# Values and out projection by halves of the queries, with the order of a pair's work written anew

## The chip, the cores and the metric

The kernel runs on one NeuronCore of a Trainium2 chip. The metric is the device time of one execution in microseconds. TensorE multiplies (its weight loads are listed apart, as PEld), VectorE (DVE), ScalarE (ACT) and GpSimd (POOL) do the elementwise work, and SyncE (SP) issues the transfers. Each engine works through its own list of instructions in the order in which they are written, and waits at semaphores for the others.

## The reference

A layer of attention and a mixture of experts over x of shape (16, 512, 256), fp32:

```python
x = x + _layernorm(_L0_attn_ref(_layernorm(x), Wq, Wk, Wv, Wo))   # 8 query heads, 4 key/value heads of 128, causal
x = x + _layernorm(_L0_ffn_ref(_layernorm(x), ...))               # shared MLP + top 2 of 8 experts
```

Inside `_L0_attn_ref`: q, k and v projections, rotary embedding of q and k, `softmax(q k^T * scale)` under a causal mask of 512 x 512, times v, and the out projection with Wo. Two query heads share one key/value head.

## The kernel before

The change lies in the attention phase (the first 1,415 us of the span); the shared MLP, the routing and the experts follow it. Attention loops over 16 batches and in each over four pairs p = 0 to 3; a pair is the two query heads that share a key/value head. The first and the last batch are written out, the 14 between are a loop.

Every fp32 operand of a matmul is split in a high and a low part of type fp32r, and each product takes three passes (high x high, high x low, low x high). So each result that is to be multiplied again is copied from PSUM twice: the high part by ScalarE (`*_high`, line 491), the low part, the rest, by VectorE (`*_low`, line 659), or for keys and queries by GpSimd (`kq_low`, line 871).

Keys and queries are cut in tiles of 128. The scores of a pair are made in five units (`UNITS`): unit 0 is the last query tile (tile 3) of head 0, unit 1 that of head 1, units 2 and 3 hold tiles 2 and 0 of head 0 and of head 1, unit 4 holds tile 1 of both heads. Only keys up to the query's own tile are computed. A unit passes through:

- `scores` (TensorE, line 343, and the mask, line 345) into one of two PSUM banks `s_ps`
- `row_max` (VectorE, line 665), `exponentials` (ScalarE, line 498), `inverse` (VectorE, line 673), `normalise` (ScalarE, line 507)
- `transposes` (TensorE, line 355) into the single bank `t_ps`, which is copied to pT by `pT_high` (ScalarE) and `pT_low` (VectorE) before the next unit's transposes may start
- `values` (TensorE, line 369) of one head: for each of the four key tiles j, three matmuls over the queries from tile j on (512, 384, 256, 128 columns) into the single bank `o_ps`; then `oT_high`, `oT_low`
- `out_projection` (TensorE, line 382) of one head: all four query tiles, three matmuls of 256 columns each, added up over the four pairs in the two banks `y_ps`

The work is staggered by hand. While the scores of pair p are made, TensorE does units 3 and 4's transposes, the values and the out projections of the pair before, and `project` makes keys (j = 0) and two queries (j = 1, 2) of the pair after. These pass through `rotate` (VectorE, lines 697 and 698), two half swaps by SP's DMAs (lines 256 and 257), `add_products` (GpSimd, line 865), `kq_high` (ScalarE) and `kq_low` (GpSimd). Scores of unit 0 wait for the first two of the three, those of unit 1 for all.

Some pairs carry more: in pair 0 the four value projections of the batch (`project_v`, line 327, then `v_high`, `v_low`) and `ln_statistics` of the next; in pair 1 the layer norm of the batch before: `y_statistics` (VectorE, lines 722 and 727), `inverse_std` (GpSimd), `y_apply` (ScalarE, line 544, writes yn), for which the first out projection of pair 1 waits, as it overwrites `y_ps`, and `add_residual`; in pair 2 `x2_statistics`, `ln_apply` and the transposes of the next batch's input (line 306, `xT_high`, `xT_low`); in pair 3 `x2_apply`, its transposes (line 394), `copy_xn2T` (VectorE, line 746) and the router's matmuls (line 405), which wait for that copy.

The order of a pair's work on each engine is that of the calls in the four `work` functions. Nothing else sets it: no planner, no priorities.

Of the kernel before, what the change touches and what calls it, by code (L numbers as in the profile page):

```python
# [14 lines left out]
P = 128  # L15
# [33 lines left out]
PIECES = sum(len(u) for u in UNITS)  # L49
PIECE0 = tuple(sum(len(u) for u in UNITS[:n]) for n in range(NU))  # L50

# [23 lines left out]
def attention_phase(nc, x, wq, wk, wv, wo, router_wT, rope_tables, masks, x1, xn2, xs, logits):  # L75
# [7 lines left out]
    with ExitStack() as ctx:  # L83
# [139 lines left out]

        def piece(b, p, u, n):

            return (b * NP + p) * PIECES + PIECE0[u] + n + 1
# [72 lines left out]
        def _(pe):  # L299
# [58 lines left out]
            def values(b, p, h):  # L358

                n = b * NH + 2 * p + h  # L360
                pair = b * NP + p
                pe.wait_ge(pT_lo, (pair + 1) * PIECES - 1 + h)
                if p == 0:

                    pe.wait_ge(ring_free, ring_base(b) + RING_V + NT)
                wait_if_any(pe, oT_lo, n)
                for j in range(NT):
                    for m, (a, c) in enumerate(PASSES):
                        mm = pe.matmul(o_ps[:, j * P:T], v_s[:, a, j, p * D:(p + 1) * D], pT[:, c, h, j, j * P:T],  # L369
                                       start=(j == 0 and m == 0), stop=(j == NT - 1 and m == 2))  # L370
                mm.then_inc(o_full, 1)

            def out_projection(b, p, h):

                n = b * NH + 2 * p + h
                pe.wait_ge(oT_lo, n + 1)
                if p == 0 and h == 0:

                    wait_if_any(pe, yn_ready, b)
                for i in range(NT):  # L380
                    for m, (a, c) in enumerate(PASSES):
                        mm = pe.matmul(y_ps[i // 2][:, (i % 2) * C:(i % 2 + 1) * C],  # L382
                                       oT[:, a, h, i * P:(i + 1) * P], wo_s[:, c, 2 * p + h, :],
                                       start=(p == 0 and h == 0 and m == 0 and i % 2 == 0),
                                       stop=(p == NP - 1 and h == 1 and m == 2), skip_group_check=True)
# [24 lines left out]
            def work(b, first, last):  # L410
                router = RING_ROUTER_LAST if last else RING_ROUTER
                for p in range(NP):
# [18 lines left out]
                    project(0)  # L431

                    scores(b, p, 1)
                    if before:
                        transposes(pb, pp, 4)
                    project(1)
                    if before:
                        values(pb, pp, 0)

                    scores(b, p, 2)  # L440
# [4 lines left out]

                    scores(b, p, 3)
                    transposes(b, p, 1)
# [3 lines left out]
                    if p == 3 and not first:  # L451
                        out_projection(pb, pp, 1)
                        transpose_xn2(b - 1, ring_base(b) + router, RING_START + router)
                    project_values(1)

                    scores(b, p, 4)
                    if p == 2 and not last:
                        transpose_xn(b + 1, ring_unit(b, RING_XT)[0], lambda k: ring_unit(0, RING_XT + k)[1])
                    transposes(b, p, 2)
                    project_values(2)  # L460
                    if before and (p < 3 or first):
# [27 lines left out]
        def _(act):  # L489
# [21 lines left out]
            def pT_high(b, p, u):  # L511
                g = b * (NP * NU) + p * NU + u
                if u < 2:

                    wait_if_any(act, o_full, (b * NP + p) * 2 - 1 + u)
# [6 lines left out]
            def oT_high(b, p, h):  # L522
                n = b * NH + 2 * p + h
# [3 lines left out]
                high_part(oT[:, HI, h, :], o_ps[:]).then_inc(oT_hi, 1)  # L527
# [47 lines left out]
            def work(b, first, last):  # L575
                for p in range(NP):
# [15 lines left out]
                    if before:  # L592
                        pT_high(pb, pp, 4)
                    exponentials(b, p, 1)
                    normalise(b, p, 0)
                    if p == 2 and not last:
                        ln_apply(b + 1, (0,))
                    if before:
                        oT_high(pb, pp, 0)
                    if p == 2 and not last:  # L600
                        ln_apply(b + 1, (1,))
                    if p == 3 and not first:
                        x2_apply(b - 1, (0, 1))
                    normalise(b, p, 1)
                    exponentials(b, p, 2)
                    kq_next(0)
                    if p == 3 and not first:
                        x2_apply(b - 1, (2, 3))
                    pT_high(b, p, 0)
                    if p == 1 and not first:  # L610
                        y_apply(b - 1, (0, 1))
                    if before:
                        oT_high(pb, pp, 1)
                    if p == 2 and not last:
                        ln_apply(b + 1, (2, 3))
                    if p == 1 and not first:
                        y_apply(b - 1, (2, 3))
                    normalise(b, p, 2)
                    pT_high(b, p, 1)
                    exponentials(b, p, 3)  # L620
                    kq_next(1)
                    normalise(b, p, 3)
                    v_next(0)
# [4 lines left out]
                    pT_high(b, p, 2)  # L628
# [28 lines left out]
        def _(dve):  # L657
# [26 lines left out]
            def oT_low(b, p, h):  # L684
                n = b * NH + 2 * p + h
                dve.wait_ge(oT_hi, n + 1)
                low_part(oT[:, LO, h, :], o_ps[:], oT[:, HI, h, :]).then_inc(oT_lo, 1)
# [68 lines left out]
            def work(b, first, last):  # L756
                router = RING_ROUTER_LAST if last else RING_ROUTER
                for p in range(NP):
# [13 lines left out]
                    if before:  # L772
                        pT_low(pb, pp, 3)
                    rotate_next(0)
                    row_max(b, p, 1)
                    inverse(b, p, 0)
                    if before:
                        pT_low(pb, pp, 4)
                    if p == 1 and not first:
                        y_statistics(b - 1)  # L780
                    inverse(b, p, 1)
                    if before:
                        oT_low(pb, pp, 0)
                    row_max(b, p, 2)
                    rotate_next(1)
                    if p == 0 and not last:
                        ln_statistics(b + 1)
                    if p == 2 and not first:
                        x2_statistics(b - 1, (0, 1))
                    inverse(b, p, 2)  # L790
                    pT_low(b, p, 0)
                    rotate_next(2)
                    if before:
                        oT_low(pb, pp, 1)
                    row_max(b, p, 3)
                    if p == 2 and not first:
                        x2_statistics(b - 1, (2, 3))
                    pT_low(b, p, 1)
                    inverse(b, p, 3)
                    v_next(0)  # L800
                    v_next(1)
                    if p == 3 and not first:
                        copy_xn2T(ring_base(b) + router, RING_START + router)
# [1175 lines left out]
```

## Time and profile before

| | us |
|---|---|
| Median of three runs | 2447.46 (2446.85 to 2449.19) |
| The profiled execution | 2446.93 |
| Its span, first to last instruction | 2445.4 |
| TensorE busy in the span | 2253.8 (92%) |
| ScalarE, VectorE, GpSimd busy | 1444.1, 1430.2, 944.8 |

A row in order of time gives the start, the length and what was run; "x12" are instructions of one kind merged. Records of neighbouring matmuls overlap, as they are pipelined, so the price of a matmul is the distance between starts and not its length. The bracket says how long the engine had been idle and who ended it. PEclk 1.00 is the full 2.4 GHz.

### The profile page before, as it was taken

To read this page: it belongs to the slowest core of one execution; us is meant where nothing else is said; L and a number is where in the kernel's file an instruction comes from. 1 tells how busy PE (TensorE), PEld (TensorE's weight loads), DVE (VectorE), ACT (ScalarE), POOL (GpSimd) and SP (SyncE) were. 2 spreads that over 40 slices of the span, in tenths; PEclk is the share of its full clock that TensorE was granted. 3 is DMA by queue.
4 is the path that set the end of the run, shared out by engine and by line. 5 is a ranking of instruction groups with operands and counts; after the bars stand their busy time and mean duration, and the time that the engine had idled before them with its cause. 6 is when DMAs were issued, how large, how long until landed. Compare 5 with 4: busy or idle time off the path is not lost. (4 is left out here: it accounts for less than half of the span.)

```text
span 2445.4 us, 46810 instructions
## 1 busy us (share of the span) xinstructions
PE 2253.8 (92%) x13826; PEld 1932.1 (79%) x13827; DVE 1430.2 (58%) x3456; ACT 1444.1 (59%) x3613; POOL 944.8 (39%) x987
## 2 busy tenths in 40 slices
PE   5779999999999999999999859699999999899996
PEld 4668888888888888888888747588878888788885
DVE  5457777677677767776766637433334444356664
ACT  4557777777777777777777733333345555444443
POOL 3234444444444444444443300666400000166673
PEclk9889999999999999999999979999999999999998
DMA  5632222222222222222222221644233333345553
GB/s 158 218 114 74 54 59 64 73 56 56 69 73 56 56 73 59 58 59 74 54 56 61 52 89 35 207 159 148 82 100 103 103 103 103 115 126 144 136 154 76
DMA packets 180645, 226.45 MB, mean 93 GB/s; under 512 B 20081, under 2 KB 141426, under 8 KB 180594
## 3 DMA queue, kind: packets, MB, share of 16 engines
q1 hardware_dynamic: 157554, 175.45, 25.5%
q0 software_dynamic: 23040, 50.35, 7.9%
q8 instruction: 28, 0.46, 0.1%
q14 instruction: 23, 0.19, 0.0%
HBM read 89.93 MB, written 85.46 MB: 72 GB/s over the span
## 5 line engine op out<-in xcount | busy, mean ns | idle before, releaser
L871 POOL TENSOR_TENSOR kq<-roped,kq 128x512 fp32r<-128x512 f32 x192 | 247.4, 1289 | 383.3 <-ACT kq L491 383.3
L985 PE MATMUL sh_h_ps<-sh_xT,shared_w_split 128*128 128x512 f32 x1536 | 381.5, 399 | 6.3 <-DVE sh_xT L1043 6.0
L865 POOL TENSOR_TENSOR roped<-rope_c,wq_in 128x512 f32<-128x512 f32 x192 | 248.0, 1292 | 279.2 <-DMA wq_in<-rope_s 228.3
L343 PE MATMUL s_ps<-kq 128*128 128x512 f32 (+3 forms) x1536 | 328.7, 337 | 28.0 <-POOL kq L871 28.0
L985 PEld LDWEIGHTS sh_h_ps<-sh_xT,shared_w_split 128*128 128x128 f32 x1536 | 286.5, 192 | 68.2 <-issue 6.7
L659 DVE TENSOR_TENSOR pT<-t_ps,pT 128x512 fp32r<-128x512 f32 (+3 forms) x512 | 230.5, 481 | 152.5 <-ACT pT L491 151.5
L498 ACT ACTIVATE probs<-s_ps,neg_max 128x512 f32<-128x512 f32 (+3 forms) x512 | 268.3, 533 | 85.9 <-DVE neg_max L665 83.4
L369 PEld LDWEIGHTS o_ps<-pT,v_split 128*128 128x128 f32 x1536 | 245.2, 190 | 53.1 <-DVE pT L659 17.3
L343 PEld LDWEIGHTS s_ps<-kq 128*128 128x128 f32 x1536 | 240.0, 193 | 52.5 <-issue 37.2
L369 PE MATMUL o_ps<-pT,v_split 128*128 128x512 f32 (+3 forms) x1536 | 269.4, 324 | 4.4 <-DVE pT L659 2.4
L491 ACT ACTIVATE pT<-t_ps 128x512 fp32r<-128x512 f32 (+3 forms) x512 | 202.0, 435 | 110.5 <-PE t_ps L355 108.9
L507 ACT ACTIVATE probs<-probs,row_inv 128x512 f32<-128x512 f32 (+3 forms) x512 | 265.4, 559 | 2.4 <-DVE row_inv L673 2.0
L665 DVE TENSOR_REDUCE neg_max<-s_ps 128x1 f32<-128x512 f32 (+3 forms) x512 | 230.6, 481 | 27.0 <-PE s_ps L345 26.0
L998 PE MATMUL sh_y_ps<-shared_w_split,sh_h_split 128*128 128x256 f32 x1536 | 211.6, 288 | 35.8 <-DVE sh_h_split L1059 35.7
L998 PEld LDWEIGHTS sh_y_ps<-shared_w_split,sh_h_split 128*128 128x128 f32 x1536 | 200.6, 193 | 55.6 <-DVE sh_h_split L1059 43.8
L355 PE MATMUL t_ps<-mask_in,probs 128*128 128x128 f32 x1280 | 198.2, 278 | 39.2 <-DVE pT L659 38.6
L1053 DVE TENSOR_TENSOR sh_hidden<-sh_h_ps,sh_gate 128x512 f32<-128x512 f32 x128 | 88.4, 690 | 222.2 <-PE sh_h_ps L985 180.9
L382 PE MATMUL y_ps<-wo_split,oT 128*128 128x256 f32 x1536 | 212.6, 290 | 5.8 <-ACT yn L544 5.8
L1521 PE MATMUL e_h_ps<-w_split,e_xT 128*128 x816 | 214.4, 398 | 0.6 <-DVE e_xT L1619 0.6
L316 PE MATMUL ring<-xnT,wq_split 128*128 128x512 f32 x768 | 209.7, 408 | 0.0
L382 PEld LDWEIGHTS y_ps<-wo_split,oT 128*128 128x128 f32 x1536 | 197.1, 194 | 11.8 <-issue 8.9
L1031 ACT ACTIVATE sh_h_split<-sh_hidden 128x512 fp32r<-128x512 f32 x128 | 80.9, 632 | 185.7 <-DVE sh_hidden L1053 185.7
(158 smaller groups left out, 3810.2 us busy)
## 6 DMA issues: line engine op xcount, KB each, us to landing
wq_in<-rope_s SPq DMA_DIRECT2D x384, 128.0 KB, 2.4
expert_rows<-filler SPq DMA_DIRECT2D x136, 128.0 KB, 1.9
e_x<-expert_rows SPq DMA_DIRECT2D x136, 128.0 KB, 2.0
expert_results<-e_y SPq DMA_DIRECT2D x136, 128.0 KB, 1.7
x_in<-_attn_hidden_states_dram SPq DMA_DIRECT2D x16, 512.0 KB, 3.9
x_res<-_attn_hidden_states_dram SPq DMA_DIRECT2D x16, 512.0 KB, 5.5
out_dram<-yn SPq DMA_DIRECT2D x16, 512.0 KB, 3.5
xn<-wkv_in SPq DMA_DIRECT2D x16, 512.0 KB, 3.5
```

Source lines behind the costliest of these rows:

```text
L343: pe.matmul(bank[:, c0:c0 + keys], kq[:, p % 2, 1 + h, a, i * P:(i + 1) * P], kq[:, p % 2, 0, c, 0:keys], start=(n == 0), stop=False)
L369: mm = pe.matmul(o_ps[:, j * P:T], v_s[:, a, j, p * D:(p + 1) * D], pT[:, c, h, j, j * P:T], start=(j == 0 and m == 0), stop=(j == NT - 1 ...
L382: mm = pe.matmul(y_ps[i // 2][:, (i % 2) * C:(i % 2 + 1) * C], oT[:, a, h, i * P:(i + 1) * P], wo_s[:, c, 2 * p + h, :], start=(p == 0 and ...
L498: ex = act.activation(probs[:, u, c0:c0 + keys], s_ps[(p * NU + u) % 2][:, c0:c0 + keys], ACT.Exp, bias=neg_max[:, u, n:n + 1], accum_out= ...
L507: nm = act.activation(probs[:, u, c0:c0 + keys], probs[:, u, c0:c0 + keys], ACT.Copy, scale=row_inv[:, u, n:n + 1])
L659: return dve.tensor_tensor(out, in_, high.bitcast(F32), ALU.subtract)
L665: mx = dve.tensor_reduce(neg_max[:, u, n:n + 1], s_ps[(p * NU + u) % 2][:, c0:c0 + (i + 1) * P], AX_X, ALU.max, negate=True)
L865: pool.tensor_tensor(roped[:, r, :], rope_c[:, r, :], rope_swapped[:, r, :], ALU.add).then_inc(rope_sum, 1)
L871: pool.tensor_tensor(kq[:, parity, j, LO, :], roped[:, r, :], kq[:, parity, j, HI, :].bitcast(F32), ALU.subtract).then_inc(kq_lo, 1)
L985: mm = pe.matmul(bank[:], w[:, a, k, m * P:(m + 1) * P], xT[:, c, k, :], start=(n == 0), stop=(n == 3 * KC - 1))
L998: mm = pe.matmul(y_ps[i // 2][:, (i % 2) * C:(i % 2 + 1) * C], h_s[:, m % 2, a, i * P:(i + 1) * P], w3_s[:, c, m, :], start=(m == 0 and n ...
L1521: mm = pe.matmul(h_ps[r % 2], xT[:, r % 2, a, k, :], w12_s[:, bass.ds(e, 1), c, k, :].rearrange("p e n -> p (e n)"), start=(m == 0), stop= ...
```

## The change

Four things.

1. `values` is called for a half of the queries of both heads (k), no longer for one head with all queries. Half 0 is query tiles 2 and 3 (`HALF_TILE`), half 1 tiles 0 and 1. Half 0 takes four key tiles: 512, 512, 512 and 256 columns; half 1 two: 512 and 256. `o_ps` holds head 0's 256 queries and then head 1's. Where a key tile serves only the second query tile of the half, the output and the moving operand have two runs of 128 columns.
2. `values` of half 0 waits only for units 0 to 3 of pT (`HALF_PIECES`), half 1 for all. `pT_high` waits for the old readers at units 0 and 2 (before 0 and 1).
3. `oT_high`, `oT_low` and `out_projection` work on the same halves; an out projection covers two query tiles of both heads, again 24 matmuls a pair.
4. The order of the calls is new on TensorE, ScalarE, VectorE and GpSimd. SP's is as before.

```diff
+HALF_TILE = (2, 0)
+HALF_PIECES = (PIECE0[4], PIECES)
...
+        def by_head(bank):
+            return bank[:].rearrange("p (h t) -> p h t", h=2)
+        def half_of(turned, part, k):
+            return turned[:, part, :, HALF_TILE[k] * P:(HALF_TILE[k] + 2) * P]
...
-                pe.wait_ge(pT_lo, (pair + 1) * PIECES - 1 + h)
+                pe.wait_ge(pT_lo, pair * PIECES + HALF_PIECES[k])
...
-                for j in range(NT):
+                for j in range(last_key + 1):
+                    q0 = max(j - first_tile, 0) * P
                     for m, (a, c) in enumerate(PASSES):
-                        mm = pe.matmul(o_ps[:, j * P:T], v_s[:, a, j, p * D:(p + 1) * D], pT[:, c, h, j, j * P:T],
+                        mm = pe.matmul(by_head(o_ps)[:, :, q0:2 * P], v_s[:, a, j, p * D:(p + 1) * D],
+                                       pT[:, c, :, j, first_tile * P + q0:(first_tile + 2) * P],
...
-                for i in range(NT):
+                for i in range(HALF_TILE[k], HALF_TILE[k] + 2):
+                    for h in range(2):
...
-                high_part(oT[:, HI, h, :], o_ps[:]).then_inc(oT_hi, 1)
+                high_part(half_of(oT, HI, k), by_head(o_ps)).then_inc(oT_hi, 1)
```

The order on TensorE (prev is the pair before; what stands in brackets is done in that pair alone):

```
before: scores 0, transposes prev 3, project 0, scores 1, transposes prev 4, project 1, values prev 0,
        scores 2, transposes 0, project 2, values prev 1, scores 3, transposes 1, [p=0 project_v 0], out prev 0,
        [p=3 out prev 1, transpose_xn2], [p=0 project_v 1], scores 4, [p=2 transpose_xn], transposes 2,
        [p=0 project_v 2], [p<3 out prev 1], [p=0 project_v 3], [p=3 route]
after:  scores 0, transposes prev 3, project 0, scores 1, project 1, transposes prev 4, values prev 0,
        scores 2, transposes 0, project 2, values prev 1, transposes 1, scores 3, [p=0 project_v 0], out prev 0,
        [p=3 transpose_xn2], [p=0 project_v 1], transposes 2, scores 4, [p=2 transpose_xn],
        [p=0 project_v 2], out prev 1, [p=0 project_v 3], [p=3 route]
```

On ScalarE after: pT_high prev 3, exponentials 0, normalise 0, exponentials 1, normalise 1, [p=2 ln_apply 0], pT_high prev 4, [p=2 ln_apply 1], oT_high prev 0, kq_high 0, [p=3 x2_apply 0 1], pT_high 0, exponentials 2, [p=1 y_apply 0 1], [p=3 x2_apply 2 3], oT_high prev 1, normalise 2, [p=1 y_apply 2 3], [p=2 ln_apply 2 3], pT_high 1, kq_high 1, exponentials 3, [p=0 v_high 0], pT_high 2, normalise 3, [p=0 v_high 1], [p=2 xT_high], exponentials 4, [p=0 v_high 2], kq_high 2, [p=0 v_high 3], normalise 4.

On VectorE after: row_max 0, pT_low prev 3, inverse 0, rotate 0, row_max 1, [p=1 y_statistics], rotate 1, inverse 1, pT_low prev 4, oT_low prev 0, row_max 2, pT_low 0, rotate 2, inverse 2, oT_low prev 1, [p=2 x2_statistics 0 1], pT_low 1, row_max 3, [p=0 ln_statistics], [p=2 x2_statistics 2 3], inverse 3, [p=0 v_low 0], pT_low 2, [p=3 copy_xn2T], [p=0 v_low 1], row_max 4, [p=2 xT_low], [p=0 v_low 2], inverse 4, [p=0 v_low 3], [p=3 keep_logits].

On GpSimd after: add_products 0, [p=1 inverse_std of y], add_products 1, kq_low 0, kq_low 1, [p=0 inverse_std of the next batch], add_products 2, [p=2 inverse_std of x2], kq_low 2, [p=1 add_residual]; before, each add_products was followed by its kq_low, and inverse_std of y stood first.

## Rows read from the trace of the kernel before

**Rows 1.** The page: busy time of each engine; one group of section 5.

```profile
PE 2253.8 (92%) x13826; PEld 1932.1 (79%) x13827; DVE 1430.2 (58%) x3456; ACT 1444.1 (59%) x3613; POOL 944.8 (39%) x987
...
L871 POOL TENSOR_TENSOR kq<-roped,kq 128x512 fp32r<-128x512 f32 x192 | 247.4, 1289 | 383.3 <-ACT kq L491 383.3
```

**Rows 2.** Stretches of one batch: length, each engine's busy time, granted clock, DMA.

```profile
586.09:604.47 18.38, 17.98 (x119) 15.40 (x118) 14.10 (x36) 14.80 (x40) 7.41 (x10) 1.00 0.20 43
...
sum 84.14, PE 81.85 PEld 69.91 DVE 59.49 ACT 63.56 POOL 37.73; mean PE 20.46 PEld 17.48 DVE 14.87 ACT 15.89 POOL 9.43
```

**Rows 3.** TensorE's waits, 576:996 (five batches): us in total, times, longest us.

```profile
PE s_ps L343 <- POOL kq L871: 5.8, 10, 0.9
...
PE t_ps L355 <- DVE pT L659: 3.0, 8, 0.5
...
PE y_ps L382 <- ACT yn L544: 2.0, 5, 0.4
```

**Rows 4.** Order of time, TensorE: start us, us, what, idle before it.

```profile
579.14 1.55 PE L327 MATMUL ring<-wv_split,xnT 128*128 128x512 f32 x6
...
580.53 0.51 PE L343 MATMUL s_ps<-kq 128*128 128x256 f32 x3
...
613.77 1.63 PE L316 MATMUL ring<-xnT,wq_split 128*128 128x512 f32 x6
...
615.24 2.04 PE L369 MATMUL o_ps<-pT,v_split 128*128 128x512 f32 x12
...
617.12 0.74 PE L343 MATMUL s_ps<-kq 128*128 128x384 f32 x3
...
618.17 0.61 PE L355 MATMUL t_ps<-mask_in,probs 128*128 128x128 f32 x4
...
618.54 1.67 PE L382 MATMUL y_ps<-wo_split,oT 128*128 128x256 f32 x12
...
620.04 0.52 PE L343 MATMUL s_ps<-kq 128*128 128x256 f32 x3
...
620.95 1.04 PE L306 MATMUL ring<-mask_in,xn 128*128 128x128 f32 x8
```

**Rows 5.** Order of time, VectorE, in the first part of pair 1.

```profile
588.98 0.69 DVE L697 TENSOR_TENSOR rope_s<-ring,tables 128x512 f32<-128x512 f32 x1
...
590.19 0.68 DVE L665 TENSOR_REDUCE neg_max<-s_ps 128x1 f32<-128x512 f32 x1
...
590.86 0.73 DVE L659 TENSOR_TENSOR pT<-t_ps,pT 128x256 fp32r<-128x256 f32 x2
...
591.51 1.41 DVE L722 BATCH_NORM_STATS2 y_stats<-y_ps 128x6 f32<-128x256 f32 x4
...
593.32 0.13 DVE L673 RECIPROCAL row_inv<-row_sum 128x1 f32<-128x1 f32 x1
```

**Rows 6.** Order of time, ScalarE, in pair 1.

```profile
590.11 0.66 ACT L491 ACTIVATE pT<-t_ps 128x256 fp32r<-128x256 f32 x2 [1.09 <-PE t_ps L355]
...
598.52 0.60 ACT L491 ACTIVATE oT<-o_ps 128x512 fp32r<-128x512 f32 x1
...
599.00 1.04 ACT L544 ACTIVATE yn<-y_ps,y_shift,y_rstd 128x256 f32<-128x256 f32 x2
...
599.90 0.93 ACT L507 ACTIVATE probs<-probs,row_inv 128x384 f32<-128x384 f32 x2
...
600.70 0.62 ACT L491 ACTIVATE pT<-t_ps 128x512 fp32r<-128x512 f32 x1
...
601.17 0.61 ACT L498 ACTIVATE probs<-s_ps,neg_max 128x384 f32<-128x384 f32 x1
...
602.08 0.67 ACT L491 ACTIVATE kq<-roped 128x512 fp32r<-128x512 f32 x1
```

**Rows 7.** Order of time, TensorE, where it waits for yn in pair 1.

```profile
599.17 0.61 PE L355 MATMUL t_ps<-mask_in,probs 128*128 128x128 f32 x4
...
600.18 1.67 PE L382 MATMUL y_ps<-wo_split,oT 128*128 128x256 f32 x12 [0.40 <-ACT yn L544]
```

More of the change, by code:

```diff
@@ L433, in work @@
                     scores(b, p, 1)
+                    project(1)
                     if before:
                         transposes(pb, pp, 4)
-                    project(1)
-                    if before:
                         values(pb, pp, 0)
@@ L444, in work @@
                         values(pb, pp, 1)
+                    transposes(b, p, 1)
                     scores(b, p, 3)
-                    transposes(b, p, 1)
                     project_values(0)
@@ L458, in work @@
                         transpose_xn(b + 1, ring_unit(b, RING_XT)[0], lambda k: ring_unit(0, RING_XT + k)[1])
-                    transposes(b, p, 2)
                     project_values(2)
-                    if before and (p < 3 or first):
+                    if before:
                         out_projection(pb, pp, 1)
@@ L591, in work @@
                     exponentials(b, p, 0)
-                    if before:
-                        pT_high(pb, pp, 4)
+                    normalise(b, p, 0)
                     exponentials(b, p, 1)
-                    normalise(b, p, 0)
+                    normalise(b, p, 1)
                     if p == 2 and not last:
@@ L773, in work @@
                         pT_low(pb, pp, 3)
+                    inverse(b, p, 0)
                     rotate_next(0)
                     row_max(b, p, 1)
-                    inverse(b, p, 0)
+                    if p == 1 and not first:
+                        y_statistics(b - 1)
+                    rotate_next(1)
+                    inverse(b, p, 1)
                     if before:
                         pT_low(pb, pp, 4)
[L779 to L782, printed above, removed]
                         oT_low(pb, pp, 0)
                     row_max(b, p, 2)
-                    rotate_next(1)
+                    pT_low(b, p, 0)
+                    rotate_next(2)
+                    inverse(b, p, 2)
+                    if before:
+                        oT_low(pb, pp, 1)
+                    if p == 2 and not first:
+                        x2_statistics(b - 1, (0, 1))
+                    pT_low(b, p, 1)
+                    row_max(b, p, 3)
                     if p == 0 and not last:
@@ L788, in work @@
                     if p == 2 and not first:
[L789 to L796, printed above, removed]
                         x2_statistics(b - 1, (2, 3))
-                    pT_low(b, p, 1)
                     inverse(b, p, 3)
                     v_next(0)
-                    v_next(1)
+                    pT_low(b, p, 2)
                     if p == 3 and not first:
                         copy_xn2T(ring_base(b) + router, RING_START + router)
+                    v_next(1)
                     row_max(b, p, 4)
@@ L807, in work @@
                             xT_low(b + 1, k, ring[(RING_START + RING_XT + k) % 2])
-                    pT_low(b, p, 2)
                     v_next(2)
```

83 lines of the change are left out of this document (47 added, 36 removed).

## The prediction

> **What bounds the kernel now.** I read the page first, then the busy time pair by pair, then the waits of five equal batches, and last the order of time inside one batch. TensorE is busy 92% of the span [rows 1]. In one steady batch (four pairs, 84.1 us) it is busy 81.85 us, ScalarE 63.6, VectorE 59.5, at a granted clock of 1.00 (2.4 GHz) [rows 2]. So TensorE's order is the bound, and the waits that count are those in which TensorE itself stands still. In 420 us they are few: 5.8 us for the low part of the next pair's keys and queries from GpSimd, 3.0 for the low part of transposed probabilities (pT), 2.0 for yn [rows 3]: 10.8 us, 2.2 a batch, in five places. As late starts they are more: the out projection that shows 0.40 us of idle time starts 1.01 after four transposes that need 0.37, so it is 0.64 late [rows 7]; some 0.2 of every wait hides in the record of the matmul before. With 0.2 for each of the five, 3.1 us a batch (an estimate). That is all that a new order can win; the rest must come from cheaper matmuls. And what it can lose is bounded by nothing but the other three queues, which run in a fixed order.
>
> I write Sn for scores of unit n, Tn for its transposes, V0/V1 for the two values calls, O0/O1 for the out projections, P for a projection of the next pair.
>
> **Values.** TensorE's prices, start to next start [rows 4]: six 512-column matmuls 1.39 us, so 0.232 each; twelve 256-column ones 1.50 with the first 0.08 late behind transposes, so 0.118 each. A V of before (three each of 512, 384, 256 and 128 columns) 1.88, two of them 3.76 a pair. Now V0 is nine of 512 and three of 256: 9 x 0.232 + 3 x 0.118 = 2.44; V1 three and three: 1.05. Together 3.49: 0.27 less, though the columns are the same 7,680: six narrow matmuls fewer, which cost far more than their columns. I take it as it stands, 1.1 a batch; ends 0.20 and 0.36 a pair (the prices read 0.01 off either way, and a 512 behind a narrow one perhaps late before and not now). The out projections have the same 24 matmuls. The copies on ScalarE and VectorE keep 512 elements and change only their pattern: nothing, since pT's four-run writes cost what plain ones do (the two-piece low part of pT takes 0.73 us, the row maximum of a plain 512 0.68 [rows 5]); ends 0 and 0.1 us for each of the four copies, and where TensorE waits for one that would be the wait's own length.
>
> In three of V0's twelve matmuls and three of V1's six (the 256-column ones) the output now has two runs of 128 columns with a gap. No matmul of rows 4 writes so. A bound from rows: if these six took double, 6 x 0.118 = 0.7 us a pair. I take nothing, since the runs are long and the matmul still delivers 256 columns one after another. The Trainium skill, "PSUM — Partial Sum Buffer", section "Specifications (TRN2)", says that any non-contiguous pattern slows matmuls significantly. By that rule the values step would be a loss of 0.4 a pair instead of a gain; no run here shows a gapped output yet.
>
> **The order.** The real question is who is late for whom. I walked the new order through pair 1 with starts from the rows (0 = its first scores). Unit costs of TensorE: S0, S1 0.77 (3 x 0.232 and a mask of 0.07); T 0.37; P 1.47 behind transposes, else 1.39; S2, S3 1.05; O 1.50 or 1.42; S4 0.9 [rows 4]. TensorE wants T0 at 0.77 + 0.37 + 1.47 + 0.77 + 1.39 + 0.37 + 2.52 + 1.05 = 8.7.
> T0 needs pT_low(4), which needs pT_high(4), and that stands on ScalarE now behind normalise(1). normalise(1) needs inverse(1), which stands on VectorE behind rotate_next(1), and in pair 1 behind y_statistics too. Before, T4's copies came ahead of all of that. Chain from the old start of row_max(1), 4.1 (590.19 in a pair that began at 586.09) [rows 2, 5]: rotate 0 and inverse(0) stand ahead as before, 0.2 later, so 4.3; row maximum and inverse(1) 0.67; y_statistics 1.81; rotation 1.21 (two operations); normalise(1) 0.65; pT_high to start of pT_low 0.75 and pT_low 0.73 [rows 5, 6]; hand-overs 0.2. Sum 10.3. **T0 of pair 1: 1.6 late.** Without y_statistics the same chain ends at 8.5: in pairs 0 and 3 just in time. In pair 2 ln_apply(0) stands in it (0.45) and both engines start behind, T0 0.4 late.
> **O0 of pair 1** waits for yn, that is for y_apply(2,3). It is 0.64 late before. Now from the end of V1: oT_high starts 0.28 later and takes 0.48, normalise(2) 0.80, y_apply(2,3) 0.90 and the last write, 0.14 more [rows 6, 7]; 2.7 in all with a hand-over; TensorE has T1 and S3, 1.5. 1.2 late.
> **T2 of pair 2** needs pT_low(1), on ScalarE behind oT_high(1), normalise(2), ln_apply(2,3): 0.28 + 0.48 + 0.80 + 0.95 + 0.61 + 0.69 + 0.13 = 3.9 after V1; TensorE has T1, S3, O0 = 2.9. 1.0 late.
> **S1 of pairs 2 and 3** needs the low keys of the last head. In pair 1, from the end of V1: y_apply to 2.6, both copies of unit 1 1.2, row_max(3) 0.7, exponentials(3) 0.95, so ScalarE is free at 5.4; T2 starts at 2.7 + 1.5 = 4.2. Counted from T2: pT_high(2) from +1.2, pT_low(2) to +2.7, row_max(4) 0.66, exponentials(4) 0.91, kq_high 0.67, kq_low 1.29 [rows 1, 6]: +6.3; TensorE has T2, S4, O1, S0, T3, P, 5.4. 0.9 late in pair 2; 0.6 in pair 3 (transpose_xn adds 0.8 on either side). Before, both are late too: 5.8 us in ten idle spells [rows 3].
> **The router of pair 3** waits for copy_xn2T, now on VectorE behind pT_low(2): T2 + 1.7, + 0.7, + 1.25 for two copies (as two parts of a rotation), + 0.2 = 3.9; TensorE has T2, S4, O1 = 2.8. 1.1 late, nothing before.
> Gone: the waits of T3 and T1 in pair 3 (3.0 us in five batches [rows 3]); from T2 to T3 TensorE now has 3.5 us of other work and from T0 to T1 2.9, where a chain through both copies needs 2.1 to 2.4 (0.65 to the copy on ScalarE, 0.6 to 0.75 to that on VectorE, 0.7 and 0.13 [rows 5, 6]). The other queues: SP's swaps keep their order, and wait on rotations that come earlier; GpSimd forms the second sum ahead of the first low part, which moves one operation of 1.29 us and which no S0 waits for, since kq_high(1) comes later than both: taken at nothing, ends -0.3 and +0.3 a batch. The granted clock: idle spells of up to 0.9 us stand in a batch at 1.00 [rows 2, 3], and none of the new ones is over 1.6, so taken at nothing; at the lower level of 1.2 GHz a matmul would take twice as long.
>
> Sum of lateness in a batch: 1.6 + 0.4 + 1.2 + 1.0 + 0.9 + 0.6 + 1.1 = 6.8 against 3.1: +3.7. Values -1.1. **+2.6 us a batch**, for some 15 of 16 batches (the first has no y work, the last no next pair): +39 us. The profiled execution took 2446.9 us, 0.5 under the median of 2447.5; the sum on the median: 2486. Seven places, each good to 0.3 us, make the batch uncertain by 2 us, the kernel by 30.
>
> **Rivals.**
> (a) Faster: the three queues catch up. The waits that hang on a lag carried from pair to pair (S1 twice, T0 of pair 2, the router: 3.0 us) don't come, because ScalarE, 76% busy in a batch, has caught up by exponentials(3). Then 3.8 of lateness against 3.1, less 1.1: -0.4 us a batch, 2441. It decides at 4.2 us of lateness a batch (3.1 + 1.1): below that the change is faster. If even pair 1 kept only its old lateness, 3.1, values alone count: -18 us, 2429; with no lateness at all 2447 - 16 x 4.2 = 2380, the floor. For it: ScalarE has room, and my walk adds up small hand-overs. Against it: the chains in pairs 1 and 2 begin from TensorE's own last step, so they repeat whatever the lag.
> (b) The PSUM pattern costs double: 0.7 us a pair, 64 pairs, +45 us on the forecast: 2531. Against it: runs of 128. "PSUM — Partial Sum Buffer" of the Trainium skill, in the section named above, stands on its side.
> (c) No change: lateness as in (a) plus one of the four, 2447.
> (d) The lateness is more than counted (y_statistics also delays the rotation of the second query head, thus the swap, the sum and S1): 0.3 in each of three places more, 2500.
>
> **How the numbers follow.** Forecast with (d) as its upper part 0.62, its own range 2455 to 2510; (a) 0.25; (b) 0.05; (c) 0.08. This kernel's measurement can tell about 0.2% (5 us) from no change. Faster 0.26, same 0.08, slower 0.66. The range 2430 to 2510 leaves out (b) and the lower part of (a).
>
> **What would show it.** TensorE's waits by line: t_ps <- pT_low up from 3.0 to about 15 us in five batches, y_ps <- yn from 2.0 to 5, s_ps <- kq not below 5, a new wait of the router's matmuls for wq_in. V0 and V1 together 3.5 us. Pair 1 near 20 us instead of 18.4, pair 3 shorter than 22.6. It is wrong if T0 of pair 1 starts under 9 us after the pair's first scores, or if the period stays under 83.9 us; the values step is wrong if two-run matmuls are spaced over 0.13 us.

## The result, and the profile after

The change makes the kernel slower: 2479.51 us (median of four runs, 2475.17 to 2484.36) against 2447.18 for the kernel before on the same chip; ratio 1.0128, 95% interval 1.0113 to 1.0143. The forecast was 2486. The profiled execution took 2484.36 us with a span of 2482.8, 37.4 longer than before. The page of the kernel after, busy time of each engine:

```profile
PE 2247.3 (91%) x13441; PEld 1912.9 (77%) x13443; DVE 1446.4 (58%) x3456; ACT 1444.7 (58%) x3613; POOL 942.2 (38%) x987
```

TensorE has 385 matmuls fewer than in [rows 1] and is busy 6.5 us less, yet the span is longer. The page cannot say why; the stretches of one batch can. Kernel after, busy time by stretch (stretch, length, then PE, PEld, DVE, ACT and POOL busy, granted clock, DMA share, GB/s). The first row is pair 0 of an earlier batch, the others are pairs 0 to 3 of one batch:

```profile
228.84:254.66 25.82, 25.82 (x138) 21.44 (x138) 15.60 (x40) 15.03 (x41) 9.24 (x10) 0.88 0.14 30
580.75:603.72 22.97, 22.97 (x138) 19.49 (x138) 15.81 (x42) 15.38 (x41) 9.24 (x10) 1.00 0.16 34
603.72:624.11 20.39, 17.76 (x113) 15.07 (x112) 15.04 (x38) 14.90 (x38) 9.18 (x10) 1.00 0.18 39
624.11:644.80 20.69, 18.94 (x122) 15.80 (x121) 14.74 (x40) 16.44 (x43) 11.30 (x10) 1.00 0.34 89
644.80:666.39 21.59, 20.57 (x138) 17.52 (x137) 14.84 (x34) 16.66 (x47) 7.83 (x7) 1.00 0.32 85
```

The same view of the kernel before, pairs 0, 2 and 3 (pair 1, 18.38, is in [rows 2]):

```profile
562.41:586.09 23.68, 23.65 (x145) 20.08 (x145) 16.20 (x43) 15.98 (x42) 10.19 (x11) 1.00 0.15 33
604.47:623.70 19.23, 18.92 (x129) 16.15 (x127) 14.13 (x39) 15.80 (x41) 10.38 (x10) 1.00 0.36 95
623.70:646.31 22.61, 21.06 (x145) 18.03 (x143) 14.88 (x35) 16.75 (x48) 9.75 (x9) 1.00 0.30 81
```

Pair by pair: -0.71, +2.01, +1.46, -1.02. The period, from the first scores of one batch to those of the next, goes from 83.90 to 85.64 us. (The 84.14 of [rows 2] is 0.24 longer, as its first stretch begins that much earlier, in the router's matmuls of the batch before.) So two pairs gain and two lose more. Beside that stands the first row: the same 138 matmuls of pair 0 take 25.82 us in place of 22.97 with no idle time, at a mean clock of 0.88. That is a second loss, of another kind.

Where it loses at full clock, the waits say. Kernel after, TensorE's waits, 580 to 1000 (us in total, times, longest us); they answer to [rows 3]:

```profile
PE t_ps L364 <- DVE pT L671: 13.2, 15, 1.6
PE y_ps L396 <- ACT yn L556: 5.2, 5, 1.0
PE s_ps L352 <- POOL kq L882: 5.1, 10, 0.7
PE ring L419 <- DVE wq_in L758: 3.1, 4, 0.8
```

Together they are 26.6 us in place of 10.8. The transposes' wait grew from 3.0 to 13.2, that for yn from 2.0 to 5.2, that for the low keys hardly moved, and the router's (3.1) is new. The longest is T0 of pair 1. Kernel after, order of time on TensorE in pair 1 (start us, us, what, idle before it):

```profile
603.72 0.86 PE L352 MATMUL s_ps<-kq 128*128 128x512 f32 x3
...
608.91 2.70 PE L381 MATMUL o_ps<-pT,v_split 128*128 128x512 f32 x12
611.45 0.69 PE L352 MATMUL s_ps<-kq 128*128 128x384 f32 x3
...
614.22 0.65 PE L364 MATMUL t_ps<-mask_in,probs 128*128 128x128 f32 x4 [1.59 <-DVE pT L671]
...
616.09 1.22 PE L381 MATMUL o_ps<-pT,v_split 128*128 128x512 f32 x6
617.14 0.60 PE L364 MATMUL t_ps<-mask_in,probs 128*128 128x128 f32 x4
...
619.79 1.67 PE L396 MATMUL y_ps<-wo_split,oT 128*128 128x256 f32 x12 [1.04 <-ACT yn L556]
```

and the same stretch on VectorE, where the cause stands:

```profile
608.25 0.68 DVE L677 TENSOR_REDUCE neg_max<-s_ps 128x1 f32<-128x512 f32 x1
608.85 1.42 DVE L734 BATCH_NORM_STATS2 y_stats<-y_ps 128x6 f32<-128x256 f32 x4
...
611.84 0.15 DVE L685 RECIPROCAL row_inv<-row_sum 128x1 f32<-128x1 f32 x1
613.33 0.76 DVE L671 TENSOR_TENSOR pT<-t_ps,pT 128x256 fp32r<-128x256 f32 x2 [1.33 <-ACT pT L503]
```

Between the row maximum of unit 1 and the reciprocal of its row sum (`inverse`) VectorE spends 3.0 us on the statistics of y and a rotation; then normalise(1), pT_high(4) (both on ScalarE) and pT_low(4) follow, and T0 starts at 10.5 in the pair. This is the chain of the prediction, which put it at 10.3.

### The profile page after: what moved, and what is told of

Its sections match the earlier page's. It is cut to its first block and busy times, and to the rows that moved or that the text cites. A ratio compares the mean times of both kernels' runs of the same rounds, so it can differ in the third digit from the quotient of the medians.

```text
span 2482.8 us, 46027 instructions
## 1 busy us (share of the span) xinstructions
PE 2247.3 (91%) x13441; PEld 1912.9 (77%) x13443; DVE 1446.4 (58%) x3456; ACT 1444.7 (58%) x3613; POOL 942.2 (38%) x987
## 5 line engine op out<-in xcount | busy, mean ns | idle before, releaser
L352 PE MATMUL s_ps<-kq 128*128 128x512 f32 (+3 forms) x1536 | 339.7, 345 | 26.2 <-POOL kq L882 26.2
L381 PE MATMUL o_ps<-pT,v_split 128*128 128x512 f32 (+1 forms) x1152 | 252.2, 363 | 1.5 <-DVE oT L671 1.5
L381 PEld LDWEIGHTS o_ps<-pT,v_split 128*128 128x128 f32 x1152 | 203.7, 189 | 42.7 <-issue 1.9
L364 PEld LDWEIGHTS t_ps<-mask_in,probs 128*128 128x128 f32 x1280 | 148.0, 144 | 86.6 <-issue 52.0
```

What stands on the lines that cost most here:

```text
L352: pe.matmul(bank[:, c0:c0 + keys], kq[:, p % 2, 1 + h, a, i * P:(i + 1) * P], kq[:, p % 2, 0, c, 0:keys], start=(n == 0), stop=False)
L364: mm = pe.transpose(t_ps[:, c:c + P], probs[:, u, c:c + P], ident)
L381: mm = pe.matmul(by_head(o_ps)[:, :, q0:2 * P], v_s[:, a, j, p * D:(p + 1) * D], pT[:, c, :, j, first_tile * P + q0:(first_tile + 2) * P], ...
```

## The experiments

All kernels were timed in three or more rounds beside the kernel before on the same chip. They ran in three groups, in which that kernel took 2444.35, 2443.59 and 2446.45 us.

**Only the halves, every order as before.** Items 1 to 3 of the change without item 4:

```diff
 (values, oT_high, oT_low, out_projection and the waits as after)
-scores 0, project 0, scores 1, project 1, transposes prev 4, values prev 0, ...
+scores 0, project 0, scores 1, transposes prev 4, project 1, values prev 0, ...   (the four orders of before)
```

> The kernel before with the values and out projections by halves, and every order of calls as it was. Theory (the values step is a gain, the new order the loss): TensorE's late starts stay at about 3.1 us a batch, values get cheaper by 0.27 to 0.4 us a pair, so 1.1 to 1.6 us a batch: 2447 - 16 x 1.1 to 1.6 = 2421 to 2430 us. Rival (the halves themselves cost, by the output in two runs or because a half of both heads is needed later than a whole head): 2445 us or more, with 256-column values matmuls spaced over 0.13 us or a new wait at values or out projection. The granted clock in pair 0 stays 1.00 by the theory that low stretches come with the wait before the router, since that wait is not there.

Measured 2456.17 us, ratio 1.0040 (1.0029 to 1.0052): slower, where a gain of some 20 us was expected. This miss teaches the most. Its stretches for pairs 0 and 3, with the sum of all four; then, in order of time, scores 3 and transposes 1 of pair 0 and the second values call of pair 1; then two of its waits of TensorE over 580 to 1000:

```profile
565.47:589.48 24.01, 23.05 (x139) 19.52 (x139) 16.22 (x43) 16.04 (x43) 10.20 (x11) 1.00 0.15 33
...
627.63:650.41 22.78, 20.50 (x138) 17.48 (x137) 15.01 (x35) 16.80 (x48) 9.61 (x9) 1.00 0.31 81
sum 84.94, PE 79.98 PEld 67.64 DVE 59.36 ACT 63.23 POOL 37.66; mean PE 20.00 PEld 16.91 DVE 14.84 ACT 15.81 POOL 9.41
```

```profile
577.07 0.69 PE L352 MATMUL s_ps<-kq 128*128 128x384 f32 x3
...
579.20 0.65 PE L364 MATMUL t_ps<-mask_in,probs 128*128 128x128 f32 x4 [0.95 <-ACT probs L521]
...
599.98 1.22 PE L381 MATMUL o_ps<-pT,v_split 128*128 128x512 f32 x6
601.03 0.69 PE L352 MATMUL s_ps<-kq 128*128 128x384 f32 x3
```

```profile
PE t_ps L364 <- DVE pT L673: 10.1, 15, 1.1
...
PE t_ps L364 <- ACT probs L521: 3.8, 4, 1.0
```

The values did get cheaper: 2.46 and 1.05, 3.51 a pair, where the prediction's prices gave 3.49. TensorE is busy 80.0 us a batch. But the period is 84.94. In the old order V1 lies between T0 and T1 and covers the copies of unit 0; with 1.88 us it nearly did, with 1.05 it no longer does. In pair 0 the transposes T1 start 2.13 us after scores 3, of which 1.05 is work: 1.1 late, against 0.2 in the kernel before. In pair 3 they are 1.2 late (0.3 before), in pairs 1 and 2 0.2. They wait for probabilities or for the copies of unit 0 (the two rows of waits). The time saved on the matmuls comes back as a wait, and more: TensorE's waits over five batches rose from 10.8 us in [rows 3] to 23.1 (with 4.7 for yn and 4.5 for the low keys). The granted clock in pair 0 stayed at 1.00 and all pairs 0 took 24.01 us but the last batch's 23.08, so the halves by themselves don't bring the low clock. What they need is a new order; the question is which.

**Only the new order of TensorE on top of it.**

```diff
 (on the kernel above, TensorE's order alone as after; ScalarE, VectorE and GpSimd as before)
-                    scores(b, p, 3)
                     transposes(b, p, 1)
+                    scores(b, p, 3)
```

> Values and out projection by halves and TensorE's new order, but ScalarE, VectorE and GpSimd in the order of the kernel before. Theory (the late starts come from what was put ahead of pT_high(4), yn and the router's copy on ScalarE and VectorE, TensorE's own order is sound): no late transposes of unit 0 in pair 1, out projection of pair 1 0.3 to 0.6 late, router on time, late starts together under 4 us a batch, 2447 less 10 to 25: 2422 to 2437 us, pair 0 always at a granted clock of 1.00. Rival (TensorE's new order is what can't be fed, whatever the others do): 5 us or more late a batch, 2455 us or more.

Measured 2559.18, ratio 1.0471 (1.0453 to 1.0488), where the theory gave 2422 to 2437: a miss, and the rival held. Its stretch for one pair 0; then a row of TensorE in it:

```profile
599.23:625.94 26.71, 24.75 (x138) 20.74 (x138) 16.15 (x41) 14.63 (x39) 9.78 (x11) 0.94 0.13 29
```

```profile
613.02 0.65 PE L364 MATMUL t_ps<-mask_in,probs 128*128 128x128 f32 x4 [1.96 <-ACT probs L519]
```

T1, now ahead of scores 3, stands 1.96 us for probabilities that ScalarE and VectorE still make in their old place; in the other three pairs of the batch it stands 1.0 to 2.1 us for the copies of unit 0. The low clock comes on top: pair 0 took 26.7 to 26.8 us in every batch from the third on but the last (24.2). The engines' orders are one thing and move together.

**The new orders with values by heads.** Here the halves are undone for the values and the out projections, in a mended form of the orders (the one of "All late places mended" below):

```diff
-                    values(b, p, k) over both heads, waits for pT_low of units 0 to 3 (k = 0)
+                    values(b, p, h) over all queries, waits for pT_low of unit 4 (h = 0)
```

> The orders of h1_mended on all engines, but values and out projection by heads, as in the kernel before. Theory (the halves are what makes the order possible: half 0 doesn't read unit 4, and they are 0.46 us a pair cheaper with what stands behind them): values of head 0 stand right behind the transposes of unit 4 and wait for pT_low(4), 2 us or more idle in each pair, 64 x 2 = 130 us on h1, 2540 or more. Rival (the new order is worth the same with heads): 2414 + 64 x 0.46 = 2443 at most.

Measured 2670.88, ratio 1.0919 (1.0897 to 1.0941). Its longest wait of TensorE over 580 to 1000:

```profile
PE o_ps L378 <- DVE pT L666: 45.2, 17, 3.0
```

That is 45.2 us in 17 waits, 2.7 each, one in every pair: by heads V0 needs unit 4, which is transposed directly ahead of it. The measured time lies above the expected 2540 because the waits are longer than the 2 us assumed and because the granted clock is only 0.92 to 0.94 in each pair of a batch. Of the orders tried here, the new one needs the halves, and the halves gain only with a new one.

**Statistics of y earlier.** The first candidate for T0 of pair 1:

```diff
-                    if p == 1 and not first: y_statistics(b - 1)     # ahead of rotate 1
+                    if p == 0 and not first: y_statistics(b - 1)     # ahead of v_low 3
```

> The changed kernel with y_statistics moved from pair 1 (between row_max(1) and rotate(1)) to the end of pair 0, ahead of the last low part of v, where VectorE stood idle for 1.6 us. Theory (y_statistics stands in the chain inverse(1), normalise(1), pT_high(4), pT_low(4) to the transposes of unit 0): those transposes in pair 1 go from 1.76 us late to under 0.3, pair 1 from 20.4 to about 18.8 us, the out projection stays 1.2 late, the total falls by about 15 x 1.6 = 24 us to 2455. Rival (ScalarE and VectorE are simply too busy there, the wait moves on): pair 1 stays at 20 us or over, with the same 1.6 us found at the out projection or at the scores of unit 1, 2475 us or more.

Measured 2463.28, ratio 1.0072 (1.0047 to 1.0098), where 2455 was expected: pair 1 went from 20.39 to 20.05 only, not to 18.8. The statistics kept VectorE busy past the end of pair 0, so row maximum 0 and all behind it came later, and T0 was still 1.4 late (idle 1.24). VectorE's idle 1.57 us in pair 0 lies ahead of the third low part of v, while the statistics went behind it. Pair 1 accounts for about 5 us of the gain; most of the rest is clock, for only two of fourteen pairs 0 ran low here against six in the kernel after.

**Statistics of y later.**

```diff
-                    y_statistics(b - 1)                # ahead of rotate 1
                     pT_low(pb, pp, 4)
+                    y_statistics(b - 1)                # behind the low part of unit 4
```

> The changed kernel with y_statistics of pair 1 moved behind pT_low(4). The first theory (it stands in the chain to the transposes of unit 0) gives: these start within 0.3 us of TensorE's arrival in pair 1 (1.76 late in the changed kernel); part of the 1.8 us comes back at the transposes of unit 1 (0.7 late, since pT_low(0) is behind the statistics), the out projection stays 1.2 late; pair 1 from 20.4 to about 19.3 us, 16 us less, 2463. Rival (the two engines' backlog at the start of a pair, not the statistics): transposes of unit 0 still 1 us or more late.

Measured 2492.30, ratio 1.0206 (1.0167 to 1.0245), where 2463 was expected: a miss. Two rows of TensorE in its pair 1, T0 and the out projection:

```profile
615.03 0.62 PE L364 MATMUL t_ps<-mask_in,probs 128*128 128x128 f32 x4
...
622.22 1.67 PE L396 MATMUL y_ps<-wo_split,oT 128*128 128x256 f32 x12 [1.92 <-ACT yn L556]
```

T0 came on time, so the cause of its lateness is shown; but the out projection then waited 1.92 us for yn, and pair 1 took 20.25 us at best. Lateness is handed from one place to the next: both hang on the same VectorE queue. The rest of the loss is clock, in two places. Pair 0 took 24.3 to 25.9 us in eleven of fourteen batches and 22.97 or 22.98 in three. Pair 1 took 21.7 to 21.8 us in nine of the fourteen. In one of these, 1044.27 to 1066.09, the granted clock is 0.92, and the out projection behind the wait of 1.92 us takes 2.03 us from start to start in place of 1.51.

**Norms behind the copies on ScalarE.**

```diff
+                    y_apply(b - 1, (2, 3))             # now ahead of oT_high and normalise 2
                     oT_high(pb, pp, 1)
                     normalise(b, p, 2)
-                    y_apply(b - 1, (2, 3))
-                    ln_apply(b + 1, (2, 3))
                     pT_high(b, p, 1)
+                    ln_apply(b + 1, (2, 3))
```

> The changed kernel with two moves on ScalarE: y_apply(2,3) of pair 1 ahead of oT_high(1) and normalise(2), ln_apply(2,3) of pair 2 behind pT_high(1). Theory (fixed order on ScalarE from the end of values to the waiting instruction): the first out projection of pair 1 goes from 1.2 us late to under 0.3, the transposes of unit 2 in pair 2 from 1.0 late to under 0.2; the scores of unit 1 in pairs 2 and 3 stay up to 0.9 and 0.4 late. 15 x 1.8 = 27 us, 2452. Rival (the lag is carried on): the transposes of unit 2 in pair 1 become late by about the same 1 us, because pT_high(1) is as late as before there, and only 15 us or less are won: 2465 or more.

Measured 2476.86, ratio 1.0133 (1.0101 to 1.0164): no gain in the total where 2452 was expected; the rival held. O0 of pair 1 and T2 of pair 2 came on time, but T2 of pair 1 was then 0.85 late and S1 of pair 2 1.1 (idle 0.99), so pairs 1 and 2 became only 0.3 and 0.7 us shorter, and ten of fourteen batches, not six, ran pair 0 at a low clock (24.62 us at 0.93 in one of them).

**The router's copy earlier.**

```diff
+                    copy_xn2T(...)                     # pair 3
                     pT_low(b, p, 2)
-                    copy_xn2T(...)
```

> The changed kernel with copy_xn2T ahead of pT_low(2) on VectorE again. Theory: the router's wait (0.8 us idle and 0.2 hidden) goes, pair 3 from 21.6 to 20.7 us, 15 x 0.9 = 13 us. Second theory, on the clock: in the changed kernel pair 0 runs in some batches with a granted clock of 0.88 and takes 25.7 us instead of 23.0; if the wait just before the router's narrow matmuls brings it about, no pair 0 has it here, and some 10 us more go: 2455 us. Rival on the clock (it comes with the longer waits in pairs 1 and 2, or with the values' shape): pair 0 still shows 0.88 in some batches, 2466 us. Rival on the wait: pT_low(2) is now late for what follows and pair 3 or the next pair 0 gives the gain back, 2479.

Measured 2451.56, ratio 1.0028 (1.0016 to 1.0040), 1.0% under the change itself; the profiled spans differ by 30.4 us. Its stretches for pairs 0 and 3 of one batch:

```profile
565.45:588.42 22.97, 22.97 (x138) 19.49 (x138) 15.93 (x42) 15.85 (x43) 9.25 (x10) 1.00 0.16 34
...
629.50:650.09 20.59, 20.32 (x139) 17.47 (x137) 14.68 (x33) 16.10 (x45) 7.84 (x7) 1.00 0.33 89
```

Pair 3 is 1.0 shorter, which is 15 us for 15 batches. The other half of the gain is in pair 0: 22.97 or 22.98 us in all fourteen batches from the third on. In the kernel after, six of these fourteen had 24.6 to 25.8. Removing one wait of 0.8 us removed them, though the waits of up to 1.6 us in pairs 1 and 2 were left as they were (13.2 us for the low part of pT in five batches, as before this edit). How such a stretch begins is seen in the kernel after, by stretch, then on TensorE:

```profile
222.00:228.84 6.84, 6.07 (x51) 5.78 (x50) 4.16 (x12) 4.05 (x15) 2.51 (x2) 0.95 0.51 146
228.84:238.68 9.84, 9.84 (x37) 7.46 (x38) 4.94 (x11) 4.18 (x11) 2.01 (x2) 0.69 0.13 29
238.68:245.50 6.82, 6.82 (x45) 5.91 (x44) 4.85 (x10) 5.33 (x15) 3.10 (x3) 1.00 0.32 69
```

```profile
226.68 2.30 PE L419 MATMUL ring<-router_w,wq_in 128*128 128x8 f32 x16 [0.77 <-DVE wq_in L758]
228.84 1.63 PE L352 MATMUL s_ps<-kq 128*128 128x512 f32 x3
```

The router stands 0.77 us, then runs sixteen matmuls of 8 columns; the scores behind them take 1.43 us for three matmuls of 512 columns in place of 0.70: the lower level, 1.2 GHz. The fall comes before them: the granted clock between 226.68 and 228.84 is already 0.83, and the sixteen narrow matmuls take 2.16 us from start to start, in place of 1.80 in the batch that ends at 666.39. The clock is back at 2.4 GHz by 238.7. With the copy early the same sixteen narrow matmuls are followed by the full clock.

**The router's copy late in the kernel before.** The opposite test:

```diff
 (kernel before)
-                    copy_xn2T(...)                     # ahead of row_max 4
                     row_max(b, p, 4)
                     ...
                     pT_low(b, p, 2)
+                    copy_xn2T(...)
```

> The kernel before with copy_xn2T moved behind pT_low(2) on VectorE, so that the router's matmuls wait about 1.5 us for it. Theory on the clock (a wait right before the router's narrow matmuls brings a low stretch in the pair 0 that follows): some pair 0 show a granted clock near 0.88 and take 2 to 3 us more than 23.7, which no pair 0 of the kernel before does; 15 x 1.5 for the wait and 5 to 30 us for the clock, 2472 to 2500. Rival (the low stretches come from the halves of values or the other waits of the new order): pair 0 at 1.00 throughout, 2465 to 2470.

Measured 2528.99, ratio 1.0352 (1.0334 to 1.0370), above the expected 2472 to 2500. Stretches of a pair 3 (without its first 0.4 us, 25.65 in all) and of the pair 0 behind it; then TensorE between them:

```profile
292.20:317.46 25.26, 20.98 (x143) 17.75 (x141) 14.66 (x36) 17.86 (x48) 10.64 (x10) 1.00 0.27 73
317.46:342.68 25.22, 25.18 (x144) 21.21 (x144) 15.87 (x41) 14.60 (x38) 8.92 (x10) 0.93 0.14 31
```

```profile
315.62 1.99 PE L405 MATMUL ring<-router_w,wq_in 128*128 128x8 f32 x16 [2.73 <-DVE wq_in L746]
```

The wait is 2.7 us, not the 1.5 expected, and makes pair 3 3.0 us longer. In the old kernel, whose pair 0 took 23.65 to 23.68 us in every batch but the last (23.27), this one wait of the router gives 25.0 to 26.4 in all fourteen. The kernel has no halves, so a wait of the router is enough for the loss of clock, at least one of 2.7 us; a wait of 0.8 alone was not tried in it.

**All late places mended.** Router's copy early as above, and:

```diff
 (VectorE)
-                    y_statistics(b - 1)
+                    inverse(b, p, 1)
                     rotate_next(1)
-                    inverse(b, p, 1)
                     pT_low(pb, pp, 4)
+                    y_statistics(b - 1)
 (ScalarE)
                     oT_high(pb, pp, 1)
+                    y_apply(b - 1, (2, 3))
+                    pT_high(b, p, 1)
                     normalise(b, p, 2)
-                    y_apply(b - 1, (2, 3))
                     ln_apply(b + 1, (2, 3))
-                    pT_high(b, p, 1)
```

> The changed kernel with every place mended that the prediction named: copy_xn2T ahead of pT_low(2); on VectorE inverse(1) ahead of rotate(1) and y_statistics behind pT_low(4); on ScalarE, behind oT_high(1), y_apply(2,3), pT_high(1), then normalise(2), ln_apply(2,3). If the seven places explain the loss, late starts fall from 6.7 us a batch to under 3 and the kernel beats both: 2447 - 16 x 1.8 (values) +/- 8 = 2410 to 2426 us. Rival (ScalarE and VectorE have too little room for a pair of 17.5 us, the waits move on to the scores of unit 1): 2440 us or more.

Measured 2413.89, ratio 0.9873 (0.9856 to 0.9889): within what was expected, and faster than both kernels. The late starts are still some 3.2 us a batch, where under 3 was expected. Sum of its stretches over one batch; all four are at 1.00:

```profile
sum 82.14, PE 79.97 PEld 67.68 DVE 60.52 ACT 63.55 POOL 37.59; mean PE 19.99 PEld 16.92 DVE 15.13 ACT 15.89 POOL 9.40
```

**Statistics of y in two parts.** The same, with two of the four tiles in the 0.8 us in which VectorE otherwise waits for the row sum of unit 1:

```diff
+                    y_statistics(b - 1, (0, 1))
                     inverse(b, p, 1)
                     rotate_next(1)
                     pT_low(pb, pp, 4)
-                    y_statistics(b - 1)
+                    y_statistics(b - 1, (2, 3))
```

> h1_mended with the statistics of y cut in two: tiles 0 and 1 ahead of inverse(1), where VectorE stood idle for 0.84 us in pair 1, tiles 2 and 3 and the sums behind pT_low(4) as before. Theory: the transposes of unit 0 keep their time (VectorE was ready 0.3 us early there), row_max(2), exponentials(2) and y_apply come 0.7 us earlier, so the out projection of pair 1 goes from 1.3 us late to 0.6, pair 1 from 19.2 to 18.5 us, 10 us less than h1: 2404. Rival: unit 0's transposes get late by the same 0.7, no change from 2414.

Measured 2404.89 (2400.56 to 2409.39), ratio 0.9824 (0.9803 to 0.9845). Stretch of its pair 1, with the sum of all four; then VectorE in it:

```profile
572.27:590.80 18.53, 17.57 (x114) 15.01 (x112) 15.05 (x38) 15.05 (x38) 9.18 (x10) 1.00 0.19 42
...
sum 81.50, PE 79.55 PEld 67.75 DVE 60.58 ACT 63.54 POOL 37.59; mean PE 19.89 PEld 16.94 DVE 15.15 ACT 15.89 POOL 9.40
```

```profile
577.39 0.75 DVE L734 BATCH_NORM_STATS2 y_stats<-y_ps 128x6 f32<-128x256 f32 x2
578.32 0.16 DVE L685 RECIPROCAL row_inv<-row_sum 128x1 f32<-128x1 f32 x1 [0.17 <-ACT probs L510]
```

This is the fastest kernel of the case: pair 1 took 20.39 in the change and 19.19 in the kernel just above. The first half of the statistics cost the reciprocal nothing, it still waited 0.17 us for ScalarE. The total came as expected, but by another way: the out projection was to go from 1.3 us late to 0.6 and is still 1.15 late, while V1 and T1 of pair 1, 0.2 and 0.3 late in the kernel above, are now on time. What is left is the out projection of pair 1 (1.15 late) and the low keys in pairs 2 and 3 (4.9 us in five batches).

## Why the prediction was right, and where its steps were not

The total was right (2486 against 2479.5, and slower). It is a sum in which the largest term was right and two others were wrong in opposite directions; that these nearly cancel is luck.

**The late starts of the new order: right, place by place.** Measured in the batch above as the distance from the start before, less the work in it. T0 of pair 1 1.76 (forecast 1.6), O0 of pair 1 1.23 (1.2), T2 of pair 2 0.98 (1.0), T0 of pair 2 0.39 (0.4), S1 of pairs 2 and 3 0.91 and 0.43 (0.9, 0.6), the router 0.95 (1.1): 6.65 against 6.8. The experiments show four of the causes: statistics behind the copy bring T0 of pair 1 on time, the norm's place on ScalarE decides O0 of pair 1 and T2 of pair 2, the copy's place the router. Those of S1 and of T0 of pair 2 were not tested by a change of their own.

**Values by halves: right.** V0 + V1 are 2.54 + 1.06 = 3.60 in the kernel after, 3.83 to 3.86 before: -0.25 a pair, -1.0 a batch against -1.1. The kernel with the halves alone has 3.51 (3.49 forecast); V0 behind transposes pays 0.08 more for its first matmul. The kernel before is dearer than its forecast 3.76 by as much, as its V0 stood waiting in front, so the difference holds. The two-run output costs nothing: V1 is three matmuls of 512 columns and three of 256, and 1.05 less 3 x 0.232 leaves 0.118 each, as for a plain one. Rival (b) is out. The Trainium skill, "PSUM — Partial Sum Buffer", section "Specifications (TRN2)", says that any non-contiguous pattern slows matmuls significantly; two runs of 128 columns don't in these traces.

**What the old order lost: counted too low.** The step "3.1 us a batch" took only starts with an idle record. Compare pair 0, which has no named wait on either side. TensorE before, then after:

```profile
566.23 1.62 PE L316 MATMUL ring<-xnT,wq_split 128*128 128x512 f32 x6
567.83 2.14 PE L369 MATMUL o_ps<-pT,v_split 128*128 128x512 f32 x12
569.81 0.74 PE L343 MATMUL s_ps<-kq 128*128 128x384 f32 x3
...
574.58 0.74 PE L343 MATMUL s_ps<-kq 128*128 128x384 f32 x3
...
575.83 0.65 PE L355 MATMUL t_ps<-mask_in,probs 128*128 128x128 f32 x4
```

```profile
584.17 1.63 PE L325 MATMUL ring<-xnT,wq_split 128*128 128x512 f32 x6
585.64 0.60 PE L364 MATMUL t_ps<-mask_in,probs 128*128 128x128 f32 x4
```

Before, the projection ahead of V0 takes 1.60 us from start to start, after 1.47: V0 stood 0.13 late for the low part of unit 4, with no idle time in the record. In pairs 1 to 3 it is 1.58, 1.64 and 1.67, so 0.61 a batch; T1 of pair 0 was 0.20 late in the same way (1.25 from scores 3, 1.05 of it work). With these the old order lost 3.9 a batch, not 3.1. The new one is free of them: V0 waits for units 0 to 3 only, and T1 now stands behind V1 without a wait. Then 6.65 - 3.9 - 1.0 = +1.75 a batch, and the periods say +1.74. The forecast was +2.6.

**The granted clock "taken at nothing": wrong.** The step read that idle spells up to 0.9 us stand at 1.00, and from that let the router's wait through. The spells in those rows lie ahead of matmuls of 128 to 512 columns; the router's lies ahead of sixteen of 8 columns, at a batch's end. That the narrow ones matter was not tested by itself. From the start of the third batch to that of the last the kernel after lost 37.0 us in the profiled execution (228.84 to 1356.57 against 226.78 to 1317.55): 13 x 1.74 = 22.6 at full clock, and 14 in five pairs 0 (12.6) and the ends of three pairs 3 (1.5); a sixth stands in the last batch. Outside these 13 batches the two executions differ by 0.4 us only, where the forecast had counted two batches more, 5 us. The spread of the total, 9 us, goes with the clock: the mean granted clock was 0.967 and 0.968 in the two runs over 2482 us, 0.971 and 0.970 in the two under 2477. The undercount (0.8 a batch, some 12 us of loss too much in the forecast) and the clock (14 too little) nearly cancel.

**Rivals.** (a), that the lag-carried waits don't come, is out: all four came, though ScalarE, VectorE and GpSimd are far from full; (c), which needed all but one of them away, is out too. (d) asked for 0.3 more in three places; T0 of pair 1 alone was 0.16 over.

**Open.** Why the clock falls in six of fourteen batches and not in all. Three kernels left the router's wait of 0.8 us as it was and had a low pair 0 in two batches of fourteen (statistics earlier), in ten (norms moved) and in eleven (statistics later). And the router's wait isn't the only way in: the kernel with TensorE's order alone has a router on time and waits of 2 us elsewhere, and pair 0 took 26.7 to 26.8 us in every batch but the last; with the statistics later a wait of 1.92 us ahead of matmuls of 256 columns was followed by a low clock in nine pairs 1 of fourteen.

## What to carry to other kernels

A cheaper block on the bounding engine may be the cover for the copies of its neighbours: before shortening it, ask which chain it hides, and move the other engines' orders with it. Measure lateness from start to start against the work between, not by idle records, since some 0.2 us of each wait here is inside the record of the matmul before. A wait of TensorE can cost more than its length, because the matmuls behind it may run at half the clock: here that took 0.8 us ahead of sixteen very narrow matmuls, or 1.9 us ahead of matmuls of 256 columns.

## What the runs showed of the hardware that was not expected

After a wait of 0.8 us (2.7 in the old kernel with the late copy) and sixteen matmuls of 8 columns, TensorE ran some microseconds at 1.2 GHz: three matmuls of 512 columns 1.43 us in place of 0.70, pair 0 up to 25.8 us in place of 22.97. In the pair itself TensorE had no idle time at all, so its busy share says nothing of this; the granted clock and the distance between starts do. By contrast, idle spells of up to 1.6 us ahead of the transposes T0 in pair 1 of the kernel after were never followed by the lower clock: that pair took 20.39 to 20.42 us in all thirteen batches from the third to the last but one.
